# A gated recurrent layer on 8 cores: three fp16 products of steps 14 to 16 replaced by two with a blended weight that GpSimd makes

### Which function is being tuned?

```python
def step(h, inp):
    x_t, prop = inp
    comb = jnp.concatenate([x_t, h], axis=-1)
    z = jax.nn.sigmoid(comb @ Wz + bz)
    r = jax.nn.sigmoid(comb @ Wr + br)
    comb2 = jnp.concatenate([x_t, r * h], axis=-1)
    h_cand = jnp.tanh(comb2 @ Wh + bh)
    h_new = (1.0 - z) * h + z * h_cand
    h_next = jnp.where(prop, jnp.tanh(h_new @ Wp + bp), h_new)
    return (h_next, h_new)
_, ys = jax.lax.scan(step, h0, (xs, do_prop))
...
x = x + gru(x, cond_1024, ...)
```

### What does the change do?

In steps 14 to 16 and passes 12 and 16 three products become two: w_hi by h_hi, and a blended weight w_hi + 65 w_lo by a low part made from 65/64 of the state, with the sums scaled by 65/64 as well. GpSimd makes the blends of the four recurrent weights, in halves of 1,024 elements per partition with two operations each: four halves while loading, one after its own work in each of steps 1 to 4. Their room is the output tile y and two slots of the loading ring. The order of TensorE's groups in these steps changes, VectorE's peaks move out of steps 14 to 16, and three of them become sums of squares on ScalarE in steps 18, 22 and 26.

```diff
@@ -44,8 +44,12 @@
...
 assert OWN_WARM % PROP == 1 and PAST_WARM % PROP == 1 and STEPS % PROP == 1
-FULL_FROM, PASS_FULL_FROM = 14, 12
-assert FULL_FROM % PROP == 2 and PASS_FULL_FROM % PROP == 0 and PASS_FULL_FROM < FULL_FROM
+LOW_FROM, PASS_LOW_FROM = 14, 12
+THREE_FROM, PASS_THREE_FROM = 17, 20
+assert LOW_FROM % PROP >= 2 and THREE_FROM % PROP == 1 and PASS_LOW_FROM % PROP == 0 and PASS_LOW_FROM < LOW_FROM and PASS_THREE_FROM % PROP == 0
+POOL_KEEPS_TO = LOW_FROM
+BLEND_SHIFT = 2.0 ** 6
+BLEND = 1.0 + 1.0 / BLEND_SHIFT
 QUADS = STEPS // PROP + 1
...
@@ -93,25 +97,27 @@
...
+BLEND_ORDER = [P_BLOCK, H_BLOCK + R, H_BLOCK + Z, H_BLOCK + C]
 W_ORDER = [Z, C, R, P_BLOCK, H_BLOCK + R, H_BLOCK + Z, H_BLOCK + C]
...
 W_PIECES, PAST_PIECES, OWN_PIECES = 2 * W_BLOCKS, PAST_PARTS, OWN_PARTS
-PEAKS = W_PIECES + OWN_PIECES + PAST_PIECES + 1
-PEAK_STEPS = [1, 2, 3, 4, PASS_FULL_FROM] + list(range(PASS_FULL_FROM + 1, LAST))
-PAST_PEAKS = [17, 18, 19, 21]
-assert len(PEAK_STEPS) == PEAKS - 1 and len(PAST_PEAKS) == PAST_PIECES
+W_PEAK_STEPS = [1, 2, 3, 4, 12, 13, 20, 22, 23, 24, 27]
+X_PEAK_STEPS = [25, 26]
+PAST_PEAK_STEPS = [17, 18, 19, 21]
+SQUARE_STEPS = [18, 22, 26]
+W_PEAKS, SQUARES = len(W_PEAK_STEPS), len(SQUARE_STEPS)
+PEAKS = OWN_PIECES + W_PEAKS + PAST_PIECES + 1
+assert W_PEAKS + SQUARES == W_PIECES and len(X_PEAK_STEPS) == OWN_PIECES and len(PAST_PEAK_STEPS) == PAST_PIECES
 PAST_SPLIT_AT = {3: 1, 8: 2, 14: 3}
...
 LOWS = OWN_PIECES + W_PIECES
-RANGES = PEAKS + LOWS
+RANGES = PEAKS + SQUARES + LOWS
 PASSES = 1 + 1 + RANGES
-TALLIES = 3
+TALLIES, FLAGS = 3, 5
 STORES = [(0, PROP), (PROP, OWN_LEN - 1), (OWN_LEN - 1, OWN_LEN)]
...
@@ -165,9 +171,17 @@
...
         y = sb("y", [P, OWN_LEN, KT, CHUNKS])
+        def blends_in(store):
+            return store.bitcast(F16).rearrange("p (b k n) -> p b k n", b=2, k=KT)
+        y_blends, ring_blends = blends_in(y[:].rearrange("p t k c -> p (t k c)")), blends_in(ring[:, 0, :])
+        w_blend = {P_BLOCK: y_blends[:, 0], H_BLOCK + R: y_blends[:, 1], H_BLOCK + Z: ring_blends[:, 0], H_BLOCK + C: ring_blends[:, 1]}
+        squared = ring[:, 1, 0:BLOCK // 2].rearrange("p (k n) -> p k n", k=HALF)
         y_part = sb("y_part", [P, KT, CHUNKS])
         peaks, ranges = sb("peaks", [P, PEAKS]), sb("ranges", [P, RANGES])
+        squares = sb("squares", [P, SQUARES])
         ones, low_flags, tally = sb("ones", [P, P], F16), sb("low_flags", [P, LOWS], F16), sb("tally", [P, TALLIES], F16)
...
@@ -238,15 +254,35 @@
...
-            return n + 1 >= FULL_FROM or n % PROP == 0 and n >= PASS_FULL_FROM
+            return n + 1 >= LOW_FROM or n % PROP == 0 and n >= PASS_LOW_FROM
+        def blends(n):
+            return LOW_FROM <= n < THREE_FROM
+        def pass_blends(n):
+            return PASS_LOW_FROM <= n < PASS_THREE_FROM
+        def blends_after(n):
+            return pass_blends(n) if n % PROP == 0 else blends(n + 1)
+        def scale_of(blended):
+            return BLEND if blended else 1.0
+        def blends_to(b):
+            return 2 * (BLEND_ORDER.index(b) + 1)
...
-            return sum(step_lows(i) + (after_prop(i) and i >= FULL_FROM) for i in range(1, n + 1))
+            return sum(step_lows(i) + (after_prop(i) and i >= LOW_FROM) for i in range(1, n + 1))
...
-            return lows_after(n - 1) + (after_prop(n) and n >= FULL_FROM)
+            return lows_after(n - 1) + (after_prop(n) and n >= LOW_FROM)
...
@@ -407,12 +443,24 @@
...
+            def blend_w(b, half):
+                pool.wait_ge(w_lo_ready, lows_to(b) - 1 + half)
+                some = slice(half * HALF, (half + 1) * HALF)
+                nc.gpsimd.tensor_scalar(w_blend[b][:, some], w_lo[:, b, some], BLEND_SHIFT + 1.0, 1.0, ALU.mult, ALU.mult).then_inc(w_lo_raised, 1)
+                pool.wait_ge(w_lo_raised, 2 * BLEND_ORDER.index(b) + half + 1)
+                nc.gpsimd.tensor_tensor(w_blend[b][:, some], w_blend[b][:, some], w_hi[:, b, some], ALU.add).then_inc(w_blend_ready, 1)
+            for b in BLEND_ORDER[:2]:
+                for half in range(2):
+                    blend_w(b, half)
             for n in range(1, PAST_WARM):
                 past_keep(n)
+                blend_w(BLEND_ORDER[2 + (n - 1) // 2], (n - 1) % 2)
...
             nc.gpsimd.tensor_copy(next_past[:, :, 0:PASTS - 1], past_h[:, :, 1:PASTS]).then_inc(past_start_kept, 1)
-            for n in range(PAST_WARM, FULL_FROM):
+            for n in range(PAST_WARM, POOL_KEEPS_TO):
                 past_keep(n)
...
@@ -440,7 +488,7 @@
...
                 act.wait_ge(own_summed[g], n)
-                nc.scalar.activation(dst[:], own_sums[g], func, scale=1.0 / SUM_SCALE).then_inc(own_done[g], 1)
+                nc.scalar.activation(dst[:], own_sums[g], func, scale=1.0 / (SUM_SCALE * scale_of(blends(n)))).then_inc(own_done[g], 1)
...
@@ -459,12 +507,14 @@
...
                 dst = p_sums(q, j)
-                nc.scalar.activation(dst, bias_seed[:, PR].unsqueeze(2).to_broadcast(list(dst.shape)), ACT.Copy).then_inc(p_seeded[j], 1)
+                blended = j == 0 and pass_blends(q * PROP)
+                nc.scalar.activation(dst, bias_seed[:, PR].unsqueeze(2).to_broadcast(list(dst.shape)), ACT.Copy, scale=scale_of(blended)).then_inc(p_seeded[j], 1)
...
                 act.wait_ge(summed[PR], q + 1)
-                nc.scalar.activation(dst[:], p_sums(q, j), ACT.Tanh, scale=1.0 / SUM_SCALE).then_inc(done[PR], 1)
+                blended = j == 0 and pass_blends(q * PROP)
+                nc.scalar.activation(dst[:], p_sums(q, j), ACT.Tanh, scale=1.0 / (SUM_SCALE * scale_of(blended))).then_inc(done[PR], 1)
...
@@ -483,7 +533,7 @@
...
                 phase, first = own_at(n)
-                nc.scalar.activation(own_sums[g], x_sums[:, g, phase, :, first:first + OWN], ACT.Copy).then_inc(seeded[g], 1)
+                nc.scalar.activation(own_sums[g], x_sums[:, g, phase, :, first:first + OWN], ACT.Copy, scale=scale_of(blends(n))).then_inc(seeded[g], 1)
...
@@ -491,6 +541,13 @@
...
                 nc.scalar.activation(dst[:], x_sums[:, g, phase, :, first:first + OWN], func, scale=1.0 / SUM_SCALE).then_inc(own_done[g], 1)
+            def square(i):
+                b, half = divmod(W_PEAKS + i, 2)
+                act.wait_ge(w_lo_ready, lows_to(H_BLOCK + C))
+                act.wait_ge(square_ready, i) if i else None
+                nc.scalar.activation(squared, w_hi[:, b, half * HALF:(half + 1) * HALF], ACT.Square, accum_out=squares[:, i:i + 1]).then_inc(square_ready, 1)
...
@@ -661,28 +720,37 @@
...
-            def piece(i):
-                if i < OWN_PIECES:
-                    return x_hi[:, i * OWN_FOLD:(i + 1) * OWN_FOLD], AX.XYZ
-                i -= OWN_PIECES
-                if i < W_PIECES:
-                    return w_hi[:, i // 2, i % 2 * HALF:(i % 2 + 1) * HALF, :], AX.XY
-                n = i - W_PIECES
-                return past_hi[:, n * PAST_FOLD:(n + 1) * PAST_FOLD], AX.XYZ
-            def peak(i):
-                src, axes = piece(i)
+            def peak(i, src, axes):
                 nc.vector.tensor_reduce(peaks[:, i:i + 1], src, axes, ALU.max, apply_absolute_value=True).then_inc(peak_ready, 1)
+            def x_peak(i):
+                peak(i, x_hi[:, i * OWN_FOLD:(i + 1) * OWN_FOLD], AX.XYZ)
+            def w_peak(i):
+                peak(OWN_PIECES + i, w_hi[:, i // 2, i % 2 * HALF:(i % 2 + 1) * HALF, :], AX.XY)
+            def past_peak(i):
+                dve.wait_ge(past_hi_ready, PAST_PARTS)
+                peak(OWN_PIECES + W_PEAKS + i, past_hi[:, i * PAST_FOLD:(i + 1) * PAST_FOLD], AX.XYZ)
...
                 nc.vector.tensor_scalar(low_flags[:, 0:OWN_PIECES], peaks[:, 0:OWN_PIECES], X_LEAST, None, ALU.is_ge).then_inc(low_flags_ready, 1)
-                nc.vector.tensor_scalar(low_flags[:, OWN_PIECES:LOWS], peaks[:, OWN_PIECES:LOWS], W_LEAST, None, ALU.is_ge).then_inc(low_flags_ready, 1)
+                nc.vector.tensor_scalar(low_flags[:, OWN_PIECES:OWN_PIECES + W_PEAKS], peaks[:, OWN_PIECES:OWN_PIECES + W_PEAKS], W_LEAST, None, ALU.is_ge).then_inc(low_flags_ready, 1)
                 nc.vector.tensor_scalar(ranges[:, 0:PEAKS], peaks[:], PART_MOST, None, ALU.is_le).then_inc(low_flags_ready, 1)
+                dve.wait_ge(square_ready, SQUARES)
+                nc.vector.tensor_scalar(low_flags[:, OWN_PIECES + W_PEAKS:LOWS], squares[:], BLOCK // 2 * W_LEAST ** 2, None, ALU.is_ge).then_inc(low_flags_ready, 1)
+                nc.vector.tensor_scalar(ranges[:, PEAKS:PEAKS + SQUARES], squares[:], PART_MOST ** 2, None, ALU.is_le).then_inc(low_flags_ready, 1)
...
                 return carry if after_prop(n) else hist[1 - n % 2]
+            def low_part(low, whole, high, blended):
+                if blended:
+                    return nc.vector.scalar_tensor_tensor(low[:], whole[:], BLEND, high[:], ALU.mult, ALU.subtract)
+                return nc.vector.tensor_tensor(low[:], whole[:], high[:], ALU.subtract)
...
@@ -690,11 +758,11 @@
...
```

(103 more changed lines are left out.)

### Where does the old version spend its time?

How to read it: one execution, slowest core, us unless ns; L and a number is a source line. 1 busy time by engine, 2 the same in 40 slices (tenths; PEclk the granted TensorE clock), 3 DMA queues, 4 the chain that set the end, 5 groups by cost and what they waited for, 6 DMA issues and landing times.

```text
span 236.7 us, 13069 instructions; the slowest of 8 cores (235.1 to 236.7 us)
## 1 busy us (share of the span) xinstructions
PE 216.9 (92%) x5852; PEld 205.2 (87%) x5852; DVE 184.5 (78%) x418; ACT 152.4 (64%) x370; POOL 32.5 (14%) x47
## 2 busy tenths in 40 slices
PE   2399899999789998999999999999999999889894
PEld 1178787899788997899899999999999999889893
DVE  1386689588788896889767886998868977888886
ACT  3376878467869868876757664675547556476641
POOL 0000000022222222243100000000013331133110
PEclk9999999999999999999999999999999999999999
DMA  5899998000000000000000000000000000200010
GB/s 111 257 351 313 337 316 289 14 3 3 3 3 6 3 7 3 4 6 3 6 3 6 4 3 6 3 6 3 6 4 4 6 3 6 93 6 3 3 73 22
DMA packets 5529, 13.57 MB, mean 57 GB/s; under 512 B 608, under 2 KB 3808, under 8 KB 4704
## 3 DMA queue, kind: packets, MB, share of 16 engines
q1 hardware_dynamic: 5184, 12.70, 16.7%
q10 hardware_dynamic: 288, 0.01, 0.1%
HBM read 11.66 MB, written 1.05 MB: 54 GB/s over the span
## 4 chain that ended last, share of the span: by engine, by line
PE 69%; DVE 9%; DMA 8%; ACT 7%; issue 4%; SPq 4%; DVEq 0%; ACTq 0%
PE own_bank L961 36%; PE past_bank L961 26%; DMA ring<-x_past_in 8%; PE spare L961 2%; ACT past_hi L499 2%; PE spare L1071 2%; PE spare L1077 2%; PE spare L1074 2%; DVE peaks L676 1%; DVE h_hi L714 1%; DVE taken L708 1%; ACT cand L443 1%; SPq L370 1%; SPq L381 1%; ACT w_store L432 1%
## 5 line engine op out<-in xcount | busy, mean ns | idle before, releaser
L961 PE MATMUL own_bank<-h_hi,w_store 128*128 128x65 f16 x1392 | 51.2, 193 | 4.4 <-DVE h_hi L745 2.4
L961 PEld LDWEIGHTS own_bank<-h_hi,w_store 128*128 128x128 f16 x1392 | 46.2, 97 | 5.9 <-issue 5.7
L961 PE MATMUL past_bank<-past_hi,w_store 128*128 128x64 f16 (+2 forms) x1008 | 46.1, 200 | 0.6 <-issue 0.6
L961 PEld LDWEIGHTS past_bank<-past_hi,w_store 128*128 128x128 f16 x1008 | 39.7, 98 | 0.8 <-issue 0.8
L486 ACT ACTIVATE own_bank<-x_sums 128x260 f32<-128x260 f32 x84 | 32.3, 391 | 4.4 <-DVE x_sums L637 2.4
L961 PE MATMUL past_bank<-past_h,w_store 128*128 128x64 f16 x912 | 34.3, 194 | 0.4
L961 PEld LDWEIGHTS past_bank<-past_h,w_store 128*128 128x128 f16 x912 | 30.3, 98 | 1.0 <-issue 0.5
L961 PE MATMUL own_bank<-rh_hi,w_store 128*128 128x65 f16 x688 | 25.4, 193 | 1.6 <-DVE rh_hi L692 1.4
L961 PEld LDWEIGHTS own_bank<-rh_hi,w_store 128*128 128x128 f16 x688 | 23.0, 97 | 2.4 <-issue 2.1
L443 ACT ACTIVATE cand<-own_bank 128x260 f32<-128x260 f32 x28 | 10.7, 384 | 18.3 <-PE own_bank L961 18.3
L708 DVE SCALAR_TENSOR_TENSOR taken<-cand,z_gate 128x260 f32<-128x260 f32 x28 | 12.0, 429 | 13.2 <-ACT cand L443 12.4
(11 more groups left out here) (100 smaller groups left out, 377.7 us busy)
## 6 DMA issues: line engine op xcount, KB each, us to landing
ring<-w_in SPq DMA_DIRECT2D x6, 1024.0 KB, 14.6
ring<-x_past_in SPq DMA_DIRECT2D x4, 780.0 KB, 10.9
ring<-w_in SPq DMA_DIRECT2D x4, 256.0 KB, 8.3
x_own<-x_own_in SPq DMA_DIRECT2D x2, 272.0 KB, 6.4
x_own<-x_own_in SPq DMA_DIRECT2D x1, 544.0 KB, 9.8
out<-y SPq DMA_DIRECT2D x1, 512.0 KB, 3.4
out<-y SPq DMA_DIRECT2D x1, 384.0 KB, 3.2
out<-y SPq DMA_DIRECT2D x1, 128.0 KB, 1.7
```

Source lines behind the costliest of these rows:

```text
L961: return nc.tensor.matmul(dst, weights, v, start=False, stop=True, skip_group_check=True)
```

### How long did it take before?

| | |
|---|---|
| time, median of 3 runs | 239.84 us |
| the profiled execution's own time | 238.6 us |
| its span (slowest core, core 3) | 236.7 us |
| spans of all cores | 235.1 to 236.7 us |
| granted TensorE clock | 0.996 to 1.000 |
| TensorE matmul busy | 216.9 us (92%), 5,852 matmuls |
| VectorE busy | 184.5 us (78%) |
| ScalarE busy | 152.4 us (64%) |
| GpSimd busy | 32.5 us (14%) |
| chain that ended last | TensorE 69%, VectorE 9%, DMA 8%, ScalarE 7% |

### What was expected?

The prediction took TensorE as the limit where the change acts, though not everywhere. From 239.84 us it took 2.7 saved and added 1.1 for lateness, slowed VectorE operations and squares: 238.2 us, range 236.5 to 242.0.

### What happened to the run time?

New time over old: 1.0714, so slower.

| | before | after |
|---|---|---|
| time, median | 239.92 us (4 runs, 239.62 to 240.36) | 257.17 us (4 runs, 256.81 to 257.30) |
| ratio, 95% interval | | 1.0714 [1.0692, 1.0737] |
| span, slowest core | 236.7 us (core 3) | 255.2 us (core 0) |
| matmuls | 5,852 | 5,676 |
| TensorE matmul busy | 216.9 us | 217.9 us |

The kernel became 17 us slower.

The account below looks back on a forecast made before the run.

Parts of the forecast that it names:

- TensorE sets the time in steps 14 to 16: Where the change acts, TensorE is the limit, though not everywhere: 48 products fewer per blended step, 1.47 us if it stays so.
- the two-product steps would save 2.7 us: Sum forecast for steps 14 to 16 with passes 12 and 16: 2.7 us saved.
- Its division: Savings of about 1.2 us in step 14, 1.45 in step 15, 0.5 in step 16; pass 16 0.45 worse, pass 12 0.
- The reason is the one foreseen: Step 16: the paired Z fill, 0.89 us, stands between the two candidate products and the chain ends last; about 0.5 us saved.
- Pass 16 0.45 us worse: Pass 16: two products and the 0.9 us R fill ahead of its result instead of three products, 0.45 us more.
- Pass 12, booked at 0: Pass 12: two products and a single fill, so no change in time.
- Squares 0.1 us: Three squares on ScalarE, charged at 0.1 us.
- GpSimd's speed, 4 to 5 us for a half, and its lateness: Loading and steps 1 to 4: blend with scaling 4 to 5 us per half; four halves fit just before step 1's work.
- 1 us for "lateness and slowed VectorE operations": Charge of 1 us for GpSimd's blends being late and for VectorE operations slowed by them.
- The way in which it would be slower, with a scaling at 4.3 us and 248 us: Loading: scaling 4.3 us per half, four halves 7 us late, each further step adds 2; about 248 us; slower 0.25.

### Why was the prediction wrong?

**The main cause.** The forecast was 238.2 us, the measured time 257.17 us. GpSimd's blends held VectorE back. The kernel before with nothing but the blends added, which no engine reads, took 258.81 us against 239.41 us (+19.4 us); the kernel after without them took 237.87 us (-1.5 us against before). In the trace after, VectorE's instructions with two inputs, and its float32 tensor-scalar, are recorded at least until the end of the GpSimd instruction inside which they start: one on 4 elements per partition with 2.08 us instead of 0.22, `past_taken` in steps 2 to 5 with 1.96 to 2.34 us instead of 0.42. VectorE's work lies on the path there: it makes the low parts of the weights and the kept sums while loading, and both states' parts in the steps, and TensorE waited for it up to 4.7 us at a time.

The Trainium skill has this as a rule: "SBUF — State Buffer", section "Who interferes with whom", says that the one pair of SBUF ports which VectorE and GpSimd share is an exclusive lock, held for the whole instruction by whichever issues first, while the other is blocked. It also says which VectorE forms contend: those with two SBUF inputs, against a GpSimd instruction that reads SBUF, and those in a mode that uses both ports; on this chip `tensor_reduce` never does. The traces agree in the forms that they show: two inputs (0.42 became 2.34 us), a float32 tensor-scalar (0.30 became 1.17 us), the reduction unchanged at 1.21 us.

Point by point:

- *That TensorE sets the time in steps 14 to 16 and that the two-product steps would save 2.7 us*: right in sum. Step 12 to pass 16 took 2.4 us less, in the kernel after as in the one without blends.
- *Its division*: steps 14 and 15 were to give 2.65 us and gave 2.84 (15.34 to 12.50 us by the starts of `h_hi`, the own state's high part), but not as forecast: step 14 gave 0.81 us and not 1.2, step 15 2.03 us and not 1.45. Step 16 was to give 0.5 and gave nothing: from one own R product to that of the pass it takes 6.67 us before (132.04 to 138.71) and after (150.22 to 156.89), and by `h_hi` it takes 0.43 us more (6.66 to 7.09). The reason is the one foreseen, only stronger: a 128-column group of matmuls of 0.89 us, the input's share of the past Z sums for two steps, stands between the two candidate products, TensorE had waited 0.51 us for `rh_hi` ahead of it, and stood still for 0.64 us behind it.
- *Pass 16 0.45 us worse*: it was 0.05 us better, 2.75 us from its product to the new `h_hi` (156.89 to 159.64) against 2.80 (138.71 to 141.51). The product did end later (tanh began 2.07 us after its start instead of 1.65), but before, VectorE was then in a peak reduction of 1.21 us (140.13), and the change had moved that away. Pass 12, booked at 0, lost 0.35 us: the input's share of the past R sums, put ahead of its second product, waited 0.70 us for VectorE to seed the bank.
- *Squares 0.1 us*: about right, 0.2 us by the kernel without blends.
- *GpSimd's speed, 4 to 5 us for a half, and its lateness*: too slow an estimate, and the wrong question. Undisturbed, a half took 3.2 us (1.04 for the scaling, 2.2 for the addition); in the kernel after the four halves of the loading were done at 48.0 and GpSimd then stood idle for 13.8 us until the past gate was ready for it, and after each blend of the steps it was idle for 2.8 to 3.1 us before its next own work could begin. It was late nowhere.
- *1 us for "lateness and slowed VectorE operations"*: **this is the step that failed.** It measured 19.3 us (257.17 with the blends, 237.87 without). The prediction priced GpSimd's work by whether it fits in GpSimd's idle time, and the effect on VectorE by a lump sum with no row behind it. The trace before had a row for it. In step 12 (timeline before):

```profile
106.29 0.73 POOL L408 TENSOR_TENSOR past_kept<-past_zh,past_h 128x256 f32<-128x256 f32 x1
...
106.71 0.60 DVE L778 SCALAR_TENSOR_TENSOR past_taken<-past_cand,past_z 128x256 f32<-128x256 f32 x1 [0.21 <-ACT past_cand L454]
```

  `past_taken` starts inside GpSimd's 0.73 us and takes 0.60 instead of 0.42 us: the same wait, with an operation a third as long. Read as "a VectorE instruction waits for the rest of GpSimd's", that row says what 29 us of GpSimd work would do at places where VectorE has something to do nearly all the time (20.6 of 24.6 us in steps 2 to 5 before).
- *The way in which it would be slower, with a scaling at 4.3 us and 248 us*: wrong in its mechanism. The scaling took 1.04 us for 1,024 elements, as long as the one of 256 elements in the trace before, so that row, with a float32 operand and no second operation, was no price for it. Its sum was off as well: four halves that end near 58 are 8 us behind the start of GpSimd's first own work at 49.98, not 7. The time went past 248 us by another road.
- *Not considered*: what a stop does to TensorE's clock. After 4.7 us of standing still it was granted 0.51 of its speed (the 1.2 GHz level) for 6.1 us, which accounts for 2.8 of the 11 us that the loading lost. In step 5, behind waits of 1.08 and 1.85 us, it was 0.50 for 2.7 us more, and four groups of matmuls took 3.70 us instead of 2.91.

### What carries over to other kernels?

Work on an idle GpSimd wasn't free here, early as it was done: price it by what VectorE has to do beside it, instruction by instruction, and take the length of GpSimd's single instructions as the wait that each such VectorE instruction may meet. Some unexplained extra time on one instance of a VectorE operation (0.60 us where its sisters take 0.42) is the sign to look for, together with an instruction of GpSimd that runs across its start. An otherwise sound gain (2.4 us here, from 176 fewer matmuls) is judged only together with the cost of its preparation, which can be run alone.

### What did the runs show of the hardware that was not expected?

- The wait goes both ways: GpSimd's addition of 1,024 elements took 2.2 us in the steps and 2.96 to 2.98 us in three of four cases during the loading, where a split of VectorE was running when it started.
- GpSimd's 65-fold scaling of 1,024 fp16 elements with two multiplications in one instruction took 1.04 us; the tensor-scalar of 256 float32 elements with one multiplication, in the last steps, took 1.08 us. Which of the two differences makes it was not tried.
- TensorE's granted clock was 0.51 for 6.1 us of work after a stop of 4.7 us, and 0.50 for 2.7 us after stops of 1.08 and 1.85 us; in the kernel with the blends in steps 1 to 4 alone no such stop occurred before step 1 and the clock stayed at 1.00.
